# Attention stage of a cross-attention and feed-forward kernel: the softmax guard in 64-row halves beside the scores, division first on VectorE, two buffers for x, residues in place

**Trace summary.** How to read it: one execution, slowest core, us unless ns; L and a number is a source line. 1 busy time by engine, 2 the same in 40 slices (tenths; PEclk the granted TensorE clock), 3 DMA queues, 4 the chain that set the end, 5 groups by cost and what they waited for, 6 DMA issues and landing times. The chain is left out here.

```text
span 1897.9 us, 23786 instructions
## 1 busy us (share of the span) xinstructions
PE 1814.7 (96%) x8720; PEld 1444.8 (76%) x8720; DVE 1326.9 (70%) x1944; ACT 1153.2 (61%) x1735; POOL 954.9 (50%) x732
## 2 busy tenths in 40 slices
PE   6789999999999999999999999987999999999999
PEld 5567777777777777777777777765778878878877
DVE  5677677677676676776776766556778768868855
ACT  4376676776776766767767767663544544544542
POOL 2246666656666566666566665661233332332322
PEclk9899999999999999999999999998999999999999
DMA  8700101311201311011132011032111211211101
GB/s 274 245 23 7 61 28 47 94 51 39 67 17 51 97 32 61 28 42 64 41 82 67 18 50 45 7 128 89 45 45 45 89 45 45 88 46 45 67 23 45
DMA packets 88580, 117.88 MB, mean 62 GB/s; under 512 B 24336, under 2 KB 37008, under 8 KB 88464
## 3 DMA queue, kind: packets, MB, share of 16 engines
q1 hardware_dynamic: 83856, 107.97, 17.6%
q10 hardware_dynamic: 4608, 8.39, 1.2%
HBM read 74.40 MB, written 41.94 MB: 61 GB/s over the span
## 5 line engine op out<-in xcount | busy, mean ns | idle before, releaser
L752 POOL TENSOR_TENSOR e_l<-e,e_h 128x512 fp32r<-128x512 f32 x256 | 343.7, 1365 | 420.4 <-ACT e_h L685 420.4
L814 DVE TENSOR_REDUCE nmax<-pg 128x8 fp32r<-128x1024 f32 x128 | 156.4, 1222 | 235.7 <-PE pg L559 235.5
L49 PE MATMUL pq<-x_h,wq_h 128*128 128x512 f32 x512 | 213.6, 417 | 22.3 <-DVE x_l L803 22.3
L49 PE MATMUL py<-wo_h,o_h 128*128 128x512 f32 x500 | 202.7, 405 | 4.9 <-POOL o_l L756 4.9
L50 PE MATMUL pq<-x_l,wq_h 128*128 128x512 f32 x512 | 200.7, 392 | 0.0
L51 PE MATMUL pq<-x_h,wq_l 128*128 128x512 f32 x512 | 200.2, 391 | 0.0
L50 PE MATMUL py<-wo_l,o_h 128*128 128x512 f32 x500 | 198.1, 396 | 0.0
L51 PE MATMUL py<-wo_h,o_l 128*128 128x512 f32 x500 | 198.1, 396 | 0.0
L756 POOL TENSOR_TENSOR o_l<-o,o_h 128x512 fp32r<-128x512 f32 x128 | 166.0, 1297 | 22.3 <-ACT o_h L701 22.3
L769 POOL TENSOR_TENSOR xr<-stage,xr 128x512 f32<-128x512 f32 x124 | 159.9, 1289 | 20.4 <-ACT stage L707 20.4
L49 PEld LDWEIGHTS pq<-x_h,wq_h 128*128 128x128 f32 x512 | 96.3, 188 | 84.9 <-issue 65.3
(11 more groups left out here) (199 smaller groups left out, 4800.2 us busy)
## 6 DMA issues: line engine op xcount, KB each, us to landing
rows<-in_x_dram SPq DMA_DIRECT2D x16, 1024.0 KB, 6.0
xr<-in_x_dram SPq DMA_DIRECT2D x64, 256.0 KB, 2.9
x_scratch<-xr SPq DMA_DIRECT2D x64, 256.0 KB, 2.0
out_dram<-res SPq DMA_DIRECT2D x15, 1024.0 KB, 5.1
x<-x_scratch SPq DMA_DIRECT2D x12, 1024.0 KB, 7.4
rows<-x_scratch SPq DMA_DIRECT2D x4, 1024.0 KB, 8.1
wraw<-in_L_xattn_Wk_dram SPq DMA_DIRECT2D x2, 1024.0 KB, 9.2
wraw<-in_L_xattn_Wv_dram SPq DMA_DIRECT2D x2, 1024.0 KB, 8.2
```

Of the source, the lines that this page charges most:

```text
L49: nc.tensor.matmul(out, w_h, x_h, start=first, stop=False)
L752: nc.gpsimd.tensor_tensor(e_l[:, h, :], e32[:, h, :], e_h[:, h, :], ALU.subtract).then_inc(el_done, 1)
L814: nc.vector.tensor_reduce(nmax[:, :, at:at + DH + 1:DH], pg[:, :, :].rearrange("p i (j h k) -> p (i j) h k", j=TT // 2, h=2), axis=AX.X, o ...
```

**Timings so far.**

| | before |
|---|---|
| time, median of 3 (lowest to highest) | 1901.71 us (1900.65 to 1902.24) |
| profiled execution: its own time | 1899.66 us |
| profiled execution: span | 1897.9 us |
| PE busy | 1814.7 us (96%) |
| PE weight loads busy (overlap PE) | 1444.8 us (76%) |
| DVE busy | 1326.9 us (70%) |
| ACT busy | 1153.2 us (61%) |
| POOL busy | 954.9 us (50%) |

**Task.**

```python
def reference(x, ctx, mask, Wq, bq, Wk, bk, Wv, bv, Wo, bo, W_r, W_k, W_v, mu_r, mu_k):   # x 4x2048x512, ctx 4x128x512
    q_in = layernorm(x)                                   # no scale, no shift
    qw = (q_in @ Wq + bq)                                 # 16 heads of 64
    kw, vw = (ctx @ Wk + bk), (ctx @ Wv + bv)             # 128 keys in a batch
    a = softmax(where(mask, qw kw^T / sqrt(64), -inf))    # for each batch and head
    x = x + (a vw) @ Wo + bo
    x = x + ffn(layernorm(x))                             # receptance-gated: sigmoid(xr W_r) * (relu(xk W_k)^2 W_v)
    return x
```

**Modification.** The guard becomes eight matmuls of 64 rows by 128 keys on the keys that the scores use, right behind the scores of the step; `kg`, its loads and its zero fill go. VectorE takes the division before the maxima. The transposes of x go through the scores' PSUM banks in steps 3 and 4 of a tile, two chunks at a time, into the second of two x buffers. VectorE adds the output to the residual row straight from PSUM; before, ScalarE copied it and GpSimd added. `e_l` and `o_l` take the memory of `e32` and `o32`. In part 1, the key bias is loaded by ScalarE's queue at the start, and the first tile's normalisation and one weight split move behind the first key results.

```diff
 # part 1
-                        sp.dma_start(bk_col[:, :], ...).then_inc(small_in, 16)          # after the second weight
+                act.dma_start(bk_col[:, :], ...).then_inc(bk_in, 16)                    # first on ScalarE
...
-                rsqrt_seed(act, 0)
-                weight_hi(2)
-                for j in range(TT):
-                    normalise(act, 0, j)
-                act.wait_ge(small_in, 48)
+                act.wait_ge(bk_in, 16)
                 for c in range(PAIRS):
...
-                    if c in (1, 4, 6):
-                        weight_hi({1: 3, 4: 4, 6: 5}[c])
+                    if c in (0, 2, 5, 7):
+                        weight_hi({0: 2, 2: 3, 5: 4, 7: 5}[c])
+                    if c == 3:
+                        rsqrt_seed(act, 0)
+                    if c in (4, 6):
+                        normalise(act, 0, c - 4)
+                        normalise(act, 0, c - 3)
 # part 2, TensorE
                     for j in range(TT):
-                        last = nc.tensor.matmul(pg[:, j // 2, j % 2 * 256:j % 2 * 256 + 256], q_h[:, u % QRING, j * P:(j + 1) * P],
-                                                kg[:, p, :, :].rearrange("p h k -> p (h k)"), start=True, stop=True)
+                        w = slice(j * P, (j + 1) * P)
+                        for h in range(2):
+                            r = slice(h * DH, (h + 1) * DH)
+                            last = nc.tensor.matmul(pg[:, h, w], q_h[r, u % QRING, w], k_h[r, p, :], start=True, stop=True)
...
                     if 0 <= s < UNITS:
                         scores(s)                       # waits for xl_done where x passed through psc
+                    u = s + AHEAD - 1
+                    if 0 <= u < UNITS:
...
+                        guard(u)
                     if s + AHEAD < UNITS:
                         query(s + AHEAD)
+                    i = output_at(s)
+                    if i is not None:
+                        if i:
+                            pe.wait_ge(x1_done, i)
+                        output(i, py[:, :], range(TT // 2))
+                    for c in x_chunks(s):               # steps 3 and 4 of a tile, two chunks each
+                        pe.wait_ge(exp_done, s + 1)
+                        transposes(T + 1, c)
+                    if i is not None:
+                        output(i, py[:, :], range(TT // 2, TT))
                     g = maxima_group(s)
                     if g is not None:
                         max_transpose(g)
-                    if turn: ...                        # transposes 0 and 1, output, transpose 2
                     if 0 <= s < UNITS:
                         values(s)
-                    if turn: ...                        # transpose 3
-                    if s + AHEAD < UNITS:
...
-                        guard(s + AHEAD)
 # part 2, ScalarE: y_copy goes, the inverse's seed of s - 1 opens the step
-                    if i is not None:
-                        y_copy(i)
 # part 2, GpSimd
-                    if i is not None:
-                        residual(i)
 # part 2, VectorE
+                    if p in (PAIRS - 2, PAIRS - 1) and T + 2 < TILES:
+                        statistics(dve, T + 2, p - (PAIRS - 2))
+                    if p == 1 and 0 <= T < TILES - 1:
+                        rstd_newton(dve, T + 1)
+                    if 0 <= s - 1 < UNITS:
+                        divide(s - 1)
                     if 0 <= s + AHEAD - 1 < UNITS:
                         maxima(s + AHEAD - 1)
-                    if 0 <= s - 1 < UNITS:
-                        divide(s - 1)
+                    for c in x_chunks(s):
+                        x_lo(T + 1, c)
                     if s + AHEAD < UNITS:
                         q_lo(s + AHEAD)
+                    if i is not None:
+                        residual(i, py[:, :])           # xr += y, from PSUM
```

More of the change, by code:

```diff
@@ L62, in norm_stages, with statistics @@
     ve, y0, ya, rstd, nmr = (small[:, i, :] for i in range(8, 13))
-    def statistics(dve, n):
+    def statistics(dve, n, half=None):
         dve.wait_ge(xa_in, 16 * n + 16)
         for j in range(TT):
-            nc.vector.bn_stats(st[:, j, :], xa[:, j, :]).then_inc(stats, 1)
+            if half is None or j // (TT // 2) == half:
+                nc.vector.bn_stats(st[:, j, :], xa[:, j, :]).then_inc(stats, 1)
+        if half == 0:
+            return
         dve.wait_ge(stats, 2 * TT * n + TT)
@@ L131, in part1 @@
         ps = [ctx.enter_context(nc.psum_tensor(f"p1_{i}", [P, 512], F32)) for i in range(8)]
-        bv_in = sem("bv_in")
+        bv_in, bk_in = sem("bv_in"), sem("bk_in")
         small_in, mask_in, ctx_in = sem("small_in"), sem("mask_in"), sem("ctx_in")
@@ L180, in _ @@
                         sp.dma_start(t["xa"], x_t[0]).then_inc(t["xa_in"], 16)
-                sp.wait_ge(small_in, 48)
+                sp.wait_ge(small_in, 32)
             @block.scalar
             def _(act):
+                act.dma_start(bk_col[:, :], d["bk"].rearrange("(c p) -> p c", p=P), allow_slow_non_contiguous=True).then_inc(bk_in, 16)
                 nc.scalar.preload_act_table_set("natural_log_exp_and_others")
@@ L278, in _ @@
                     nc.vector.tensor_tensor(c_l[:, c, :], ps[4 + c][:, :], c_h[:, c, :], ALU.subtract).then_inc(c_lo, 1)
-                statistics(dve, 0)
                 weight_lo(1)
-                rstd_newton(dve, 0)
-                weight_lo(2)
-                dve.wait_ge(small_in, 48)
+                dve.wait_ge(bk_in, 16)
                 for c in range(PAIRS):
@@ L289, in _ @@
                                                    kout_h[:, c % 4, :], ALU.add, ALU.subtract).then_inc(k_lo, 1)
-                    if c in (2, 5, 7):
-                        weight_lo(3 + c // 3)
+                    if c in (0, 2, 5, 7):
+                        weight_lo({0: 2, 2: 3, 5: 4, 7: 5}[c])
+                    if c == 1:
+                        statistics(dve, 0)
+                    if c == 3:
+                        rstd_newton(dve, 0)
                 def value_lo(i):
@@ L363, in in_wraw, with both_types @@
             return nc.alloc_sbuf_tensor_at(name, shape, F32R, offset=t["wraw_at"] + third * 4 * DC * D)
+        def both_types(name, name_r, shape):
+            at = -(-nc.sbuf_base // 32) * 32
+            return sb(name, shape), nc.alloc_sbuf_tensor_at(name_r, shape, F32R, offset=at)
         k_h, k_l = sb("k_h", [P, PAIRS, KEYS], F32R), sb("k_l", [P, PAIRS, KEYS], F32R)
-        kg = in_wraw("kg", 0, [P, PAIRS, 2, KEYS])
         v1_h = sb("v1_h", [P, PAIRS, 2, P], F32R)
@@ L372, in part2 @@
         xa, xa_in, xn_ready, xt_done = t["xa"], t["xa_in"], t["xn_ready"], t["xt_done"]
-        x_h, x_l = in_wraw("x_h", 1, [P, DC, TOK]), in_wraw("x_l", 2, [P, DC, TOK])
+        x_h = in_wraw("x_h", 0, [P, 2, DC, TOK])
+        x_l = [in_wraw("x_l0", 2, [P, DC, TOK]), sb("x_l1", [P, DC, TOK], F32R)]
         q_h, q_l = sb("q_h", [P, QRING, TOK], F32R), sb("q_l", [P, QRING, TOK], F32R)
-        e32, e_h, e_l = sb("e32", [P, 2, TOK]), sb("e_h", [P, 2, TOK], F32R), sb("e_l", [P, 2, TOK], F32R)
-        inv0, res0, o32 = sb("inv0", [P, TOK]), sb("res0", [P, TOK]), sb("o32", [P, TOK])
-        o_h, o_l = sb("o_h", [P, PAIRS, TOK], F32R), sb("o_l", [P, PAIRS, TOK], F32R)
+        e32, e_l = both_types("e32", "e_l", [P, 2, TOK])
+        e_h = sb("e_h", [P, 2, TOK], F32R)
+        inv0, res0 = sb("inv0", [P, TOK]), sb("res0", [P, TOK])
+        o32, o_l = both_types("o32", "o_l", [P, PAIRS, TOK])
+        o_h = sb("o_h", [P, PAIRS, TOK], F32R)
         nmax, nmax_t = sb("nmax", [P, TT, P], F32R), sb("nmax_t", [P, TOK], F32R)
@@ L381, in part2 @@
         xr = sb("xr", [P, TT, D])
-        stage = sb("stage", [P, 2, 512])
         statistics, rsqrt_seed, rstd_newton, normalise = norm_stages(nc, t)
@@ L388, in part2 @@
         next_in = sem("next_in")
-        kg_in, k_in, v_in = ([sem(f"{n}{i}") for i in range(2)] for n in ("kg_in", "k_in", "v_in"))
-        pick_set, kg_set, v_set, nmax_set = sem("pick_set"), sem("kg_set"), sem("v_set"), sem("nmax_set")
+        k_in, v_in = ([sem(f"{n}{i}") for i in range(2)] for n in ("k_in", "v_in"))
+        pick_set, v_set, nmax_set = sem("pick_set"), sem("v_set"), sem("nmax_set")
         xr_in, x1_out = [sem(f"xr_in{j}") for j in range(TT)], [sem(f"x1_out{j}") for j in range(TT)]
@@ L397, in part2 @@
         oh_done, ol_done, xb_done = sem("oh_done"), sem("ol_done"), sem("xb_done")
-        y_mm, y_read, x1_done, x1_last = sem("y_mm"), sem("y_read"), sem("x1_done"), sem("x1_last")
+        y_mm, x1_done = sem("y_mm"), sem("x1_done")
         x_t = d["x"].rearrange("(n j p) d -> n p j d", p=P, j=TT)
@@ L404, in part2 @@
         HALF = [slice(0, PAIRS // 2), slice(PAIRS // 2, PAIRS)]
-        KG, KK, VV = 2, 2, 4
+        KK, VV = 2, 4
         x_banks_first = [px[:, 0, :], px[:, 1, :], py[:, :], psc[:, 0, :]]
-        x_banks = [pg[:, 0, :], pg[:, 1, :], pq[:, :], py[:, :]]
```

(121 more changed lines are left out.)

33 lines of the change are left out of this document (removed).

**Effect.** Change in run time: -1.4%.

| | before | after |
|---|---|---|
| time, median (lowest to highest) | 1901.72 us (1900.65 to 1902.24) | 1874.15 us (1872.30 to 1876.29) |
| ratio, 95% interval | | 0.9856 (0.9839 to 0.9873) |
| profiled execution: its own time, span | 1899.66 us, 1897.9 us | 1876.29 us, 1874.5 us |
| PE busy | 1814.7 us (96%) | 1813.2 us (97%) |
| DVE busy | 1326.9 us (70%) | 1346.5 us (72%) |

The kernel is 27.6 us faster. PE's busy time is the same within 2 us, so what went is idle time. The profiled execution before lies 2.1 us under its median and the one after 2.1 us over its own, so the difference of the two traces is 23.4 us.

The account below looks back on a forecast made before the run. TensorE was taken to bound part 2, busy 147.44 of 150 us, so gains come from shorter matmuls and fewer waits. Sum: 1901.7 - 15 - 20 - 5 - 5 - 3 = about 1854 us, range 1830 to 1884.

Parts of the forecast that it names:

- a shorter guard: Guard in each step: four pairs of 128 columns take about 0.44 us, 0.12 less, 15 us over 128 units.
- waits at the turns of the tiles: Each tile's first query waits for x's residue, 22.3 us in all; two buffers and earlier transposes take 20 us off.
- the division ahead of the maxima: VectorE's order in part 2: the result reaches the values earlier, taking off most of 5.8 us of waits, say 5.
- 5 in part 1: Part 1's wait for key residues is 5.3 us; earlier key results should give about 5.
- smaller things: Two runs of transposes per tile in place of three, and no padded keys to load: perhaps 3 us more.
- the halves overlap: Guard's 64-row halves pair as score matmuls do; otherwise eight take 1.12 us, 72 us more in all, ending near 1940 us.
- VectorE's new work: Output addition on VectorE, about 0.7 us a unit; stays below TensorE's step of about 9 us, tight in steps with statistics.

**Why the forecast had the right direction and was 20 us too large.**

The forecast was 1854 us by five savings: 15 us by a shorter guard, 20 by waits at the turns of the tiles, 5 by the division ahead of the maxima, 5 in part 1 and 3 by smaller things. The time was 1874.15 us, 27.6 below the 1901.72 of the kernel before.

**The main cause of the gain is the wait at the turns, and its size was right.** TensorE's first query of a tile stood 22.3 us in all for the residue of the new x, 1.28 us at each of 15 turns and 3.0 in the first tile; after the change it stands 1.6 us, in the first tile alone. A turn costs 1.73 us over plain steps instead of 3.07, so 1.34 us, 20 us over 15 turns (a turn is the two steps in which the next tile's x is transposed). What made the wait was not the single buffer but an order on ScalarE: the last chunk's split stood behind the three operations that seed the inverse, and so began 2.0 us after its transposes had started. With that one line moved ahead of the seed in the kernel before, and nothing else, the time fell to 1882.02 us, 19.3 us less. The changed kernel with one x buffer, and the split ahead of the seed, took 1883.52 us, 9.4 more than with two, and had 0.3 us of wait at each turn. The second buffer and the earlier transposes do take the wait away; the smaller move would have taken most of it. The forecast named the wait, and the means that the change brings, but did not ask what held the residue up.

**The step that failed is the guard's 15 us.** That the halves overlap was right: eight take 0.49 us where four full ones took 0.56. But the forecast took all of the 0.56 us for the guard's own, and 0.09 of it was not. The guard stood in front of the scores, and the last 128-row matmul in front of 64-row work takes some 0.09 us longer than its likes: the guard's fourth took 0.21 us, the other three 0.12 each. So the four took 0.47 us of their own, and the halves take 0.39 plus the 0.09 that now falls on them in front of the query. In the changed kernel the values stand in front of the scores and carry the 0.09 us (1.38 to 1.47 us), while the scores, now with the guard behind them, lose it (1.13 to 1.04). What is left is 0.08 us in the guard, and the query takes 0.03 of that back (2.84 to 2.87), for a cause that no run isolates. So a plain step fell by 0.04 us, which is 3.4 us in the 14 middle tiles. With the guard alone changed to halves, at the old place in the kernel before, the time was 1901.98 us beside 1901.99: there guard and scores gave 0.12 us of a plain step, and values and query took 0.14. At the new place, with one x buffer, the time was 1883.52 us with halves and 1889.52 with a full guard; in the traces 3.3 us of that lie in the steps and 2.4 ahead of the first scores, where the padded keys are loaded again. The halves could not save half: a pair of 128 columns takes 0.11 us, and a full matmul of 256 columns only 0.12.

**The 5 us for the division ahead of the maxima did not come as such.** The wait for the division went from 5.8 to 1.7 us, and 6.4 us of waits for the maxima took its place, in three short steps of the first and last tile. Those tiles became 6.8 us longer in the trace. More than half of that is the clock: behind a wait of 2.3 us the granted clock stood at 0.53 for 3.6 us, near its lower level of 1.2 GHz, and in the changed kernel with part 1 as before, with the same 6.4 us of waits and a clock of 1.00, the two tiles were only 2.9 us longer. Part of the fall from 5.8 to 1.7 us is that slower TensorE as well: the run with a clock of 1.00 still waits 4.0 us for the division. But the order was no side matter: with the maxima first again, the changed kernel took 1908.58 us, 34.4 more. Since the guard now runs inside the step, VectorE waits for it (172.1 us in that run), the division starts later, and one of its operations falls into GpSimd's work and takes 1634 ns instead of 693; no run tells the two apart. Against the kernel before the traces show no gain by the order (waits for division and maxima of 6.0 us before, 8.1 after), and no run takes it there alone; it pays for the guard's new place.

**Part 1 and the start of part 2 came as forecast or better.** With part 1 as it was, the changed kernel took 1879.07 us, so its move is worth 4.9 us of a forecast 5. The first scores follow the first transposes 3.6 us sooner; the forecast had 3 us for the transposes' runs and the padded keys' loads together, and did not put them in this stage. No run isolates the transposes; where the padded keys went or came together with the guard's form, the first scores moved by 0.9 us (97.8 to 97.0, the kernel before with the halves alone) and by 2.4 us (88.6 to 91.0, the changed kernel with one x buffer and a full guard).

**VectorE's new work did no harm.** The output addition takes 683 ns, as estimated from its neighbours (0.7 us), and VectorE is busy 111 of 150 us where TensorE now has no idle time at all.

The sum in the trace: 5.6 us in part 1, 3.6 at the start of part 2 and 22.2 in the 14 middle tiles (18.8 at their turns, 3.4 in plain steps), less 6.8 in the first and last tile and 1.2 behind, is 23.4. The medians differ by 27.6, as the profiled execution before lies 2.1 us under its median and the one after, with the lower clock in its two tiles, 2.1 us over; whether the other executions had that clock there is not known.

**What to carry to other kernels.**

When a busy engine waits for a producer, follow the producer's own engine back before buying memory: here one operation stood behind three that could wait, and moving it alone was worth 19.3 us, where the whole change gave 27.6. A cheaper instruction on a full engine has to be measured with its neighbours, by starts over the whole step: the slot next to work of another shape carries the cost of the change of shape, and that cost passes to a neighbour when the slot is reshaped. When work is moved to a later place in a step, look at which engine's order was tuned to its old place.

**What the runs showed of the hardware.**

- Going from matmuls of 128 rows to those of 64 rows, or back, costs about two tenths of a microsecond on TensorE: some 0.09 us on the last matmul ahead of the change and 0.10 on the first behind it. In the changed kernel the last 128-row matmul ahead of the scores takes 0.32 us to the next start where its likes take 0.23, and the first pair of scores takes 0.34 where the next takes 0.24. The Trainium skill, "TensorEngine Tiling (Array Packing)", Key Properties, says that a change of the tiling mode drains the engine; the trace agrees with such a cost. Short matmuls at the change pay the same: of four with 256 columns ahead of 64-row work the first three take 0.12 us each and the last 0.21, and behind 64-row work the first takes 0.23 and the others 0.12.
- VectorE's operation with both inputs in SBUF (128x512 float32, tiles `res` and `inv`) took 693 ns by the median in the changed kernel and 1634 ns with the maxima first, where it starts inside GpSimd's pair of residues; these grow too, from 2.5 to 3.0 us. The operations that read PSUM stayed at 683 and 695 ns. The timeline with the maxima first:
```profile
653.95 2.98 POOL L721 TENSOR_TENSOR e_l<-e,e_h 128x512 fp32r<-128x512 f32 x2 [5.49 <-ACT e_h L675]
654.15 1.63 DVE L777 SCALAR_TENSOR_TENSOR res<-res,inv 128x512 f32<-128x512 f32 x1
```
  The Trainium skill, "SBUF — State Buffer", SBUF: two separate sides, says that a VectorE operation with two SBUF inputs and a GpSimd operation that reads SBUF lock each other out of a shared pair of ports, and that the one that starts first keeps it. By that rule the operation, started 0.2 us into the first residue of some 1.3 us, would wait 1.1 us and then run its 0.69; the trace, with 1.63 us, agrees roughly. In the step before, VectorE's operation starts 0.1 us ahead of the residue instead; there it takes 0.69 us, and the residue 1.74.
- Behind a wait of 2.3 us for the maxima in the first tile, matmuls of 512 columns showed 0.63 us busy instead of 0.40 for 3.6 us, at a granted clock of 0.53, near the lower level of 1.2 GHz (columns: window, length, PE, PEld, DVE, ACT and POOL busy, clock, DMA share, GB/s):
```profile
99.00:103.40 4.40, 2.10 (x11) 1.50 (x10) 3.46 (x5) 3.33 (x6) 3.74 (x3) 1.00 0.00 0
103.40:107.00 3.60, 3.60 (x19) 2.45 (x17) 0.50 (x1) 2.25 (x4) 0.00 (x0) 0.53 0.00 0
```
  In the changed kernel with part 1 as before, the same wait of 2.3 us was followed by a clock of 1.00, so the wait did not bring the lower clock every time.
